# Batch norm sums of the last node pass: two SBUF accumulators over the whole pass, in place of two strided sums and a matmul per group

## What was changed

In the last node pass VectorE adds each group's rows, and its squares, to a 128 x 1536 accumulator in SBUF, one for each. After the last group two strided sums over the accumulators make the 128 x 2 x 256 that one matmul with the column of ones adds up. The matmul per group and its semaphore go; so do the zero column and the two matmuls with it. ScalarE's square of a group now waits for the accumulation of two groups before. The other two node passes lose two memsets each.

```diff
--- before.py
+++ after.py
@@ -1479,7 +1479,9 @@
             two_ident, bend_by = sb1("two_ident", [P, P]), sb1("bend_by", [P, 1])
             twice, rsq, var2, std2, rstd2 = (sb("twice", [P, G, C]), sb("rsq", [P, G]), sb("var2", [P, G]),
                                              sb("std2", [P, G]), sb("rstd2", [P, G]))
-        part, one_col, zero_col = sb("part", [P, 2, C], slots=2), sb1("one_col", [P, 1]), sb1("zero_col", [P, 1])
+        if not norm:
+            row_sum, square_sum, part = sb1("row_sum", [P, G, C]), sb1("square_sum", [P, G, C]), sb1("part", [P, 2, C])
+        one_col = sb1("one_col", [P, 1])
         turn_ps = [ctx.enter_context(nc.psum_tensor(f"{name}_turn{n}", [P, 2, C], F32)) for n in range(PAIRS)]
         y_ps = [ctx.enter_context(nc.psum_tensor(f"{name}_y{n}", [P, 2, C], F32)) for n in range(PAIRS)]
         both_ps = [turn_ps, y_ps]
@@ -1503,8 +1505,8 @@
         inverted = T("inverted", 2)
         kept = T("kept", 1)
         squared = T("squared", 1)
-        reduced = T("reduced", 2, lead=SL)
-        totalled = T("totalled", 1, lead=SL)
+        row_added, square_added = T("row_added", 1, lead=SL), T("square_added", 1, lead=SL)
+        reduced = nc.alloc_semaphore(f"{name}_reduced")
         total = T("total", 1)
         stored = [T(f"stored{u}", 16) for u in range(SL)]
         s_set = nc.alloc_semaphore(f"{name}_set")
@@ -1561,10 +1563,7 @@
             def _(pe):
                 turned.open(pe)
                 mapped.open(pe)
-                totalled.open(pe)
                 pe.wait_ge(s_set, 1)
-                if not norm:
-                    pe.matmul(stat_ps[0:1, :], zero_col[:], part[0][:].rearrange("p s f -> p (s f)"), start=True, stop=False)
 
                 def turn_group(g, u, turn, parts, tiles):
                     pe.wait_ge(loaded[u].sem, loaded[u].at(turn))
@@ -1585,11 +1584,6 @@
                                 ins = pe.matmul(y_ps[n][0:parts, j % 2, :], x_T[u % 2][:, n, j % 2, h * P:h * P + parts],
                                                 matrix[:, h, :], start=(h == 0), stop=(h == H - 1))
                         ins.then_inc(mapped.sem, 1)
-
-                def total_group(g, u, turn, parts, tiles):
-                    pe.wait_ge(reduced.sem, reduced.at(g))
-                    pe.matmul(stat_ps[0:1, :], one_col[0:parts, :], part[u % 2][0:parts].rearrange("p s f -> p (s f)"),
-                              start=False, stop=False).then_inc(totalled.sem, 1)
 
                 def double_group(g, u, turn, parts, tiles):
                     pe.wait_ge(ready.sem, ready.at(g - 2))
@@ -1605,12 +1599,10 @@
                 if hyper:
                     pipeline(pe, SL, (0, double_group))
                 if use_mm:
-                    if norm:
-                        pipeline(pe, SL, (1, turn_group), (0, map_group))
-                    else:
-                        pipeline(pe, SL, (1, turn_group), (0, map_group), (-1, total_group))
+                    pipeline(pe, SL, (1, turn_group), (0, map_group))
                 if not norm:
-                    pe.matmul(stat_ps[0:1, :], zero_col[:], part[0][:].rearrange("p s f -> p (s f)"), start=False, stop=True
+                    pe.wait_ge(reduced, 2)
+                    pe.matmul(stat_ps[0:1, :], one_col[:], part[:].rearrange("p s f -> p (s f)"), start=True, stop=True
                               ).then_inc(total.sem, 1)
 
             @block.scalar
@@ -1649,7 +1641,7 @@
                 def square(g, u, turn, parts, tiles):
                     at = (slice(0, parts), slice(0, tiles))
                     act.wait_ge(added.sem, added.at(g, all_added(tiles)))
-                    act.wait_ge(reduced.sem, reduced.at(g - 2))
+                    act.wait_ge(square_added.sem, square_added.at(g - 2))
                     act.activation(half[u % 2][at], res[u][at], ACT.Square).then_inc(squared.sem, 1)
                     store(g, u, parts, tiles)
 
@@ -1684,10 +1676,11 @@
 
             @block.vector
             def _(dve):
-                for t in (ready, added, reduced):
+                for t in (ready, added, row_added, square_added):
                     t.open(dve)
-                dve.memset(part[0][:], 0.0)
-                dve.memset(zero_col[:], 0.0)
+                if not norm:
+                    dve.memset(row_sum[:], 0.0)
+                    dve.memset(square_sum[:], 0.0)
                 if hyper:
                     dve.tensor_scalar(two_ident[:], k.ident[:], 2.0, None, ALU.mult)
                     dve.tensor_scalar(bend_by[:], k.slope[:], -1.0, 1.0, ALU.mult, ALU.add)
@@ -1778,16 +1771,14 @@
                 def add_up_rows(g, u, turn, parts, tiles):
                     at = (slice(0, parts), slice(0, tiles))
                     dve.wait_ge(added.sem, added.at(g, all_added(tiles)))
-                    dve.wait_ge(totalled.sem, totalled.at(g - 2))
-                    dve.tensor_reduce(part[u % 2][0:parts, 0, :], res[u][at].rearrange("p j f -> p f j"),
-                                      mybir.AxisListType.X, ALU.add)
+                    dve.wait_ge(row_added.sem, row_added.at(g - 1))
+                    dve.tensor_tensor(row_sum[at], row_sum[at], res[u][at], ALU.add).then_inc(row_added.sem, 1)
 
                 def add_up_squares(g, u, turn, parts, tiles):
                     at = (slice(0, parts), slice(0, tiles))
                     dve.wait_ge(squared.sem, squared.at(g))
-                    dve.tensor_reduce(part[u % 2][0:parts, 1, :], half[u % 2][at].rearrange("p j f -> p f j"),
-                                      mybir.AxisListType.X, ALU.add).then_inc(reduced.sem, 2)
-
+                    dve.wait_ge(square_added.sem, square_added.at(g - 1))
+                    dve.tensor_tensor(square_sum[at], square_sum[at], half[u % 2][at], ALU.add).then_inc(square_added.sem, 1)
 
                 if hyper:
                     pipeline(dve, SL, (-1, reciprocals), (1, add), (-1, shifts), (-1, rstd_squared), (0, join),
@@ -1799,6 +1790,11 @@
                 else:
                     pipeline(dve, SL, (AHEAD, partial(fill, engine=dve)), (-1, add_up_squares), (0, add), (0, add_up_rows))
                 if not norm:
+                    dve.wait_ge(row_added.sem, row_added.at(NG))
+                    dve.wait_ge(square_added.sem, square_added.at(NG))
+                    for s, sums_of in enumerate((row_sum, square_sum)):
+                        dve.tensor_reduce(part[:, s, :], sums_of[:].rearrange("p j f -> p f j"),
+                                          mybir.AxisListType.X, ALU.add).then_inc(reduced, 1)
                     dve.wait_ge(total.sem, 1)
                     dve.tensor_copy(stat_rows[:], stat_ps[0:1, :].rearrange("p (s f) -> p s f", s=2))
```

## The program it belongs to

```python
def _L3_gnn_ref(x, edge_weight, W_rel, b_rel, W_root, gamma, beta, edge_index, batch):
    src, dst = (edge_index[0], edge_index[1])
    msg = x[src] * edge_weight[:, None]
    agg = jax.ops.segment_sum(msg, dst, num_segments=x.shape[0])
    out = agg @ W_rel.T + b_rel + x @ W_root.T
    mean = out.mean(axis=0)
    var = out.var(axis=0)
    out = (out - mean) * jax.lax.rsqrt(var + EPS) * gamma + beta
    out = jax.nn.relu(out)
    out = jax.nn.relu(out + x)
    return out
...
x = _layernorm(x + _L3_gnn_ref(x, edge_weight, ...), axis=-1)
```

## Where the time went without the edit

| | before |
|---|---|
| time, median of 3 runs | 6967.52 us (6964.39 to 6969.81) |
| the profiled execution's own time | 6967.52 us |
| its span in the profile | 6965.5 us |
| granted clock of TensorE, mean | 0.859 |
| VectorE (DVE) busy over the span | 5122.3 us, 74% |
| GpSimd (POOL) busy over the span | 4346.3 us, 62% |
| TensorE (PE) busy over the span | 4888.6 us, 70% |
| ScalarE (ACT) busy over the span | 2772.7 us, 40% |
| first gather of the last node pass starts | 5722.59 us |
| its last gather starts | 6257.84 us |

### One profiled run, no edit

How to read it: one execution, slowest core, us unless ns; L and a number is a source line. 1 busy time by engine, 2 the same in 40 slices (tenths; PEclk the granted TensorE clock), 3 DMA queues, 4 the chain that set the end, 5 groups by cost and what they waited for, 6 DMA issues and landing times. The chain is left out here.

```text
span 6965.5 us, 88840 instructions
## 1 busy us (share of the span) xinstructions
PE 4888.6 (70%) x19614; PEld 2964.4 (43%) x19614; DVE 5122.3 (74%) x11199; ACT 2772.7 (40%) x6048; POOL 4346.3 (62%) x4068
## 2 busy tenths in 40 slices
PE   7899829999988878656755775777777689990000
PEld 2444414444447767545653222333333576760000
DVE  8777756666656664695477998676666569998999
ACT  0688702222235553101203776455555323332333
POOL 0566613434347767676676776566665667777776
PEclk9999959999999989768977888988888799995555
DMA  0222212222236667676676887222221576765665
GB/s 3 38 40 40 36 56 75 81 75 81 75 110 227 227 202 226 188 199 192 203 228 222 305 304 270 63 70 70 70 70 60 167 212 226 228 217 214 237 229 202
DMA packets 590944, 1051.97 MB, mean 151 GB/s; under 512 B 173742, under 2 KB 424401, under 8 KB 590852
## 3 DMA queue, kind: packets, MB, share of 16 engines
q10 hardware_dynamic: 202512, 410.18, 16.0%
q1 hardware_dynamic: 225420, 327.63, 15.8%
q0 software_dynamic: 162928, 313.25, 15.7%
HBM read 710.13 MB, written 438.84 MB: 165 GB/s over the span
## 5 line engine op out<-in xcount | busy, mean ns | idle before, releaser
L1554 POOL DMA_INDIRECT node_g<-sums,node_idx x1173 | 1283.2, 1094 | 453.2 <-issue 351.3
L818 POOL DMA_INDIRECT hyp_rows<-sums,hyp_meta x588 | 620.3, 1055 | 249.4 <-issue 165.6
L879 DVE TENSOR_TENSOR_SCAN hyp_acc<-hyp_keep,hyp_acc,hyp_turn 128x512 f32<-128x512 bf16 x392 | 480.3, 1267 | 381.7 <-PE hyp_turn L837 381.7
L1044 POOL DMA_INDIRECT att_src_rows<-in_x_dram,att_meta x196 | 206.5, 1054 | 526.7 <-DMA att_reset<-reset 432.3
L837 PE MATMUL hyp_turn<-ident,hyp_rows 128*128 128x128 f32 x1568 | 270.3, 328 | 375.8 <-DMA hyp_rows<-sums,hyp_meta 315.6
L930 ACT ACTIVATE hyp_res<-hyp_row,hyp_meta 128x256 f32<-128x256 f32 x392 | 164.2, 470 | 702.9 <-PE hyp_row L850 702.9
L1894 POOL DMA_INDIRECT nodes<-gat_dst_rows,gat_meta x196 | 246.0, 1255 | 300.0 <-ACT gat_dst_rows L2033 249.6
L1585 PE MATMUL node_y<-w_Ws,node_x_T 128*128 128x256 f32 x1564 | 377.9, 402 | 75.9 <-DVE node_res L1707 75.9
L837 PEld LDWEIGHTS hyp_turn<-ident,hyp_rows 128*128 128x128 f32 x1568 | 216.6, 168 | 437.6 <-DMA hyp_rows<-sums,hyp_meta 312.1
L1664 ACT ACTIVATE node_res<-node_res,node_shift,node_rstd 128x256 f32<-128x256 f32 (+1 forms) x782 | 398.1, 593 | 1.6 <-DVE node_shift L1749 1.6
L850 PE MATMUL hyp_row<-w_W,hyp_acc 128*128 128x256 f32 x1568 | 365.2, 388 | 0.0
(11 more groups left out here) (393 smaller groups left out, 14028.2 us busy)
## 6 DMA issues: line engine op xcount, KB each, us to landing
sums<-hyp_res ACTq DMA_DIRECT2D x196, 512.0 KB, 3.7
nodes<-node_res ACTq DMA_DIRECT2D x130, 768.0 KB
node_x<-nodes SPq DMA_DIRECT2D x130, 768.0 KB
node_x<-in_x_dram SPq DMA_DIRECT2D x65, 768.0 KB
nodes<-node_twice ACTq DMA_DIRECT2D x65, 768.0 KB, 4.8
rooted<-node_res ACTq DMA_DIRECT2D x65, 768.0 KB
final_x<-nodes SPq DMA_DIRECT2D x65, 768.0 KB
final_y<-rooted SPq DMA_DIRECT2D x65, 768.0 KB
```

The costliest lines, as they stand in the source:

```text
L818: pool.indirect_dma_start(out=rows[u][:, t, :], out_offset=None, in_=table, in_offset=bass.IndirectOffsetOnAxis(ap=meta[u][:, IDX + t:IDX ...
L879: dve.tensor_tensor_scan(acc[u][:, h, :], keep[u][:], turn_ps[u % WB][:, h, :], acc[(u - 1) % SL][:, h, CH - 1:CH], ALU.mult, ALU.add).the ...
L1554: pool.indirect_dma_start(out=g_in[u][0:parts, j, :], out_offset=None, in_=sums, in_offset=bass.IndirectOffsetOnAxis(ap=idx[u][0:parts, j: ...
```

## Measured

Run time went up by 1.6%.

| | before | after |
|---|---|---|
| time, median | 6966.35 us (6964.39 to 6969.81, 4 runs) | 7080.20 us (7079.15 to 7085.21, 4 runs) |
| ratio | | 1.0164, 95% interval 1.0147 to 1.0182 |
| span of the profiled execution | 6965.5 us | 7078.8 us |
| VectorE busy over the span | 5122.3 us | 4992.5 us |
| GpSimd busy over the span | 4346.3 us | 4464.3 us |

The kernel became 1.6% slower. VectorE lost 130 us of work over the span, GpSimd gained 118 us. These are the groups of the last node pass after the change, GpSimd's first, with busy us, mean ns of one, then idle before and its releasers; they answer to the earlier trace rows.

The account below looks back on a forecast made before the run. GpSimd's gathers, 8.21 us a group, were taken to bound the last node pass; 2.2 us more in each of 65 groups made 143 us, the ends about nil, giving 7110 us against 6966.35 before, range 7065 to 7170.

Parts of the forecast that it names:

- GpSimd, not VectorE, sets the pass, though VectorE has no idle time: Last node pass: GpSimd's six gathers, 8.21 us a group, set the time, so freeing VectorE alone gains nothing.
- The swap takes VectorE from 5.66 to about 3.5 us a group of sums: Last node pass: two whole-row adds of 1.76 us replace 5.66 us of strided sums; VectorE falls to about 6.35 us a group.
- Each whole-row add stretches a gather from 1.00 to about 2 us: Last node pass: a gather that meets a whole-row SBUF add lasts 2.04 us, as seen in another pass, instead of 1.00.
- 2.2 us more a group, at least 1.9: Last node pass: gather stalls from two adds lengthen each group by 2.2 us, 143 us over 65 groups; at least 1.9 us.
- twice 0.94 us at least: Last node pass: lower bound of 1.9 us a group, from two new stalls at 0.94 us each.
- The ends of the pass come to nil: Around the last node pass: final sums (5.7 us) replace the last group's, memsets cost a microsecond or two; about nil.
- The way to the other side: Last node pass: gathers slip between adds, the copy's stall disappears, 7.8 us a group, 27 us earlier, 6940 us; faster 0.06.

## Looking back

### Why the kernel became slower, and where the forecast of it held and missed

**The main cause.** GpSimd issues six gathers a group in the last node pass, 1.30 us from one to the next, and that sets the pass. The change put two VectorE adds of 128 x 1536 with both inputs in SBUF into each group, and a gather that GpSimd begins while such an add runs is held until the add is over. The 391 gathers went from 417.3 to 532.1 us; those 114.8 us account for the 113.9 us that the kernel lost. Two runs show that it is the adds, and which property of them: without them, all waits of the change kept, the kernel took 6959.95 us, and with their second input taken from PSUM, at the same length and at the same place in VectorE's order, 6959.66 us, against 7080.20 us for the change and 6966.35 us before.

**"GpSimd, not VectorE, sets the pass, though VectorE has no idle time": right.** Both engines looked full. Six gathers at 1.30 us and one stretch of about 0.4 us make 8.2 us a group, and in the kernel before GpSimd's gaps between the gathers were nearly all the 0.3 us of issue, and none of them a wait for VectorE. With the bias copy of the kernel before moved to ScalarE the kernel took 6936.36 us: it gained 28 us, the 27.2 us by which the gathers shortened, and not the 61.3 us that VectorE was spared. And without the adds or any other sums inside the pass it took 6959.95 us: 5.66 us of VectorE work a group less, for 4.4 us in all.

**"The swap takes VectorE from 5.66 to about 3.5 us a group of sums": right, and worth nothing.** The adds measured 1758 and 1751 ns, as the same form did in the second node pass of the kernel before (1759 ns). VectorE spent the gain waiting, 254.1 us, for gathered rows.

**"Each whole-row add stretches a gather from 1.00 to about 2 us": right.** The evidence was ahead of the result in another pass, where such an add stood beside the same gathers. After the change two gathers in six last about 2.1 us. But not every gather that meets an add is stretched: 63 gathers were 0.54 us or more under way when an add of the rows began, and they lasted 1.00 us. It is the gather that begins under an add that is held, one for each add. The Trainium skill says it too: by its page "SBUF — State Buffer", section "Who interferes with whom", a VectorE instruction with two SBUF inputs contends with a GpSimd instruction that reads SBUF, since its second input comes through a read port that the two engines share, and one in the two-port mode contends in any case. Here the traces agree for the first kind: 2.1 us for a gather that begins under an add with two inputs in SBUF, 1.00 us under a strided sum or an add with an input in PSUM. The bias copy, with one input in SBUF, stretched the gather that it fell into to 1.45 us and would be one of the second kind; no run here shows which mode it is in. The Trainium skill has it on the same page, in the same section, that whichever of the two starts first keeps the other out for its whole instruction. The traces agree in part. In the run without the adds the 14 copies that began 0.57 to 0.79 us into a gather lasted 0.97 to 1.19 us, where most take 0.96 us: VectorE waited for GpSimd. But the gather does not keep VectorE out for the whole of its 1.00 us: copies that began in its first 0.53 us made the gather wait, and an add that began 0.54 us or more into one cost neither side anything (1.76 us for the add, 1.00 us for the gather).

**"2.2 us more a group, at least 1.9": the step that was mis-sized.** A gather that nothing on VectorE holds up takes 998 ns, 390.2 us for all 391. What the gathers took beyond that is (532.1 - 390.2) / 65 = 2.18 us a group after the change and (417.3 - 390.2) / 65 = 0.42 us before, so 1.77 us more, 115 us and not the 143 us that were forecast. The two stalls measured about 1.1 us each, or 2.2 us together: that is the whole excess, and the forecast put it on top of the 0.42 us that the copy cost before. What was missed is that nearly all of the copy's 0.42 us goes away. VectorE now runs add, copy, add in a row; the gather that the first add held does most of its work under the copy and ends 0.12 us behind it, and the next begins only under the second add. The copy is left with about 0.1 us a group, the difference between 0.98 us from add's end to gather's end where it follows the add and 0.87 us where it does not. So the bound "twice 0.94 us at least" was not one: it left out that a new stall can cover the old one. The two adds cost nearly alike: with the squares' add alone the kernel took 7016.34 us, 56 us over the kernel without adds, and the other add brought 64 us more.

**"The ends of the pass come to nil": nearly.** Two memsets of 1.34 us put the first gather 1.27 us later, and the end of the pass is 2.44 us shorter. VectorE is no longer behind the gathers and begins the last full group's adds 1.26 us behind the start of the last gather, where it was 5.05 us; what follows, with two strided sums over the accumulators in place of the last groups' sums and matmuls, takes 1.3 us longer.

**The way to the other side, in which the gathers slip between the adds: it did not happen in the change, but it exists.** With each add cut into six of 128 x 256 the kernel took 6970.40 us, within 0.1% of the one before. A row of six takes 2.10 us instead of 1.76 us and is still the better, as a gather that is held waits for the rest of one short add, 0.35 us, and not for that of one of 1.75 us.

### What to carry to other kernels

Before work is made cheaper on a full engine, look whether another engine beside it is full too, and what the new instruction does to that one: a strided sum of 2.9 us cost the gathers nothing, an add of 1.76 us cost the gather that began under it 1.1 us. Where GpSimd writes descriptors all the time, keep long VectorE instructions with two SBUF inputs, and f32 copies from SBUF to SBUF, out of its way: read one input from PSUM, give the copy to ScalarE, or cut the instruction into short ones. Cutting each add into six took back 110 of the 114 us here. When stalls are added up, ask which of them will lie under one another.

### What the runs showed of the hardware that was not expected

- The hold ends with each instruction. With back-to-back adds of 128 x 256, some 0.35 us each, the mean of all gathers of the pass was 1081 ns; with adds of 128 x 1536 over the same data it was 1361 ns.
- The strided sum of six tiles (2.9 us) and an add with one input in PSUM (1.75 us) both read and write SBUF for as long or longer, and gathers beside them lasted 1.00 us.
- An add with two inputs in SBUF holds a gather only at its start. A gather that began under such an add, and met no copy, ended 0.86 to 0.88 us behind the add's end, wherever in the add it began; one that was 0.54 us or more under way when the add began lasted 1.00 us. In the second node pass of the kernel before, one that was only 0.20 us under way was not held either (1.00 us).
- The f32 copy acts later in a gather too. In the run without the adds nearly every gather that began under a copy ended 0.85 to 0.88 us behind the copy's end, one into which a copy fell within 0.53 us of its start ended 0.11 to 0.13 us behind it, and when the copy fell 0.57 to 0.79 us behind the gather's start it was the copy that waited. An order that fits this is a read of SBUF at the gather's start and writes of it later on; that order is inferred, and no run here tests it.
